# Two attentions: each bf16 part stored once and loaded in three pieces, clears on another engine, a division taken in three steps

### What does this kernel compute?

```python
x = x + _L2_attn_ref(_layernorm(x), Wq, bq, Wk, bk, Wv, bv, gamma, beta)   # "sa"
x = x + _L3_attn_ref(_layernorm(x), q_w, k_w, v_w, out_w, out_b)           # "ba"

def _L2_attn_ref(...):            # H = 8
    xn = layer_norm(x) * gamma + beta
    q, k = heads(xn @ Wq + bq), heads(xn @ Wk + bk)
    v = (xn @ Wv + bv)            # D * H columns, summed over H at the end
    p = softmax(q @ k.T / sqrt(dk))
    return (p @ v) summed over H

def _L3_attn_ref(...):            # H = 16, key blocks of 64
    for K_blk, V_blk in blocks:
        scores = Q @ K_blk.T * SCALE
        m_new = maximum(m, scores.max(-1)); corr = exp(m - m_new)
        e = exp(scores - m_new); s = e.sum(-1)
        l = s * corr + s          # as written, the old l is not carried
        out = out * corr + e @ V_blk
    return (out / l) @ out_w.T + out_b
```

### What does the change do?

Each part is stored once, so DRAM holds 3 blocks a head in place of 6, with 6 stores a group in place of 12. A load of a stack is three transfers, each taking the first one, two or three parts of the head, so that the rows pair up to the same six products. In ba the copy for the row scores (partitions 0 up) is loaded three heads ahead once the row scores of the head in that buffer are done, and the copy for the key scores (partitions 64 up) two heads ahead as before, under a semaphore of its own. The clears move from GpSimd to the start of ScalarE's layer norm; the reduction of the value weights moves on VectorE to behind the norm's statistics. The bias of v is made once and added by VectorE where v is copied. Projections write other PSUM banks. In ba the negated maximum is one reduce over all 16 blocks, and the reduce over 15 blocks follows it; the division's three operations stand between row maxima, one at a time (two and one in sa).

```diff
-def layer_norm(k, tag, twice=False, affine=None, affine_in=None, place=None):
+def layer_norm(k, tag, twice=False, affine=None, affine_in=None, place=None, first_scalar=None, second_vector=None):
...
+        if second_vector is not None:
+            second_vector(v)
...
+        if first_scalar is not None:
+            first_scalar(a)
...
-    order = {"q": (0, 0, 0, 1, 1, 2), "k": (0, 1, 2, 0, 1, 0)}
+    windows = {"q": (3, 1, 2), "k": (2, 3, 1)}
...
-    stk = {n: nc.dram_tensor(f"{tag}_{n}stk", (N, KR, S), BF16, kind="Internal").ap() for n in "qk"}
+    stk = {n: nc.dram_tensor(f"{tag}_{n}stk", (N, 3 * HD, S), BF16, kind="Internal").ap() for n in "qk"}
...
+    def clear(a):
+        c_ = Chain(a, a_own)
+
+        def fill(tile, value):
+            c_.do(nc.scalar.activation(tile, k.mhalf[0:tile.shape[0], 0:1].to_broadcast(list(tile.shape)), ACT.Identity, scale=-2.0 * value))
+
+        for g in range(3):
+            fill(qs[g][:, :], 0.0)
+            fill(ks[g][:, :], 1.0)
+            fill(vh[g][:, :, :].rearrange("p n e -> p (n e)"), 0.0)
+        fill(vall[:, :, :, :].rearrange("p n t e -> p (n t) e")[:, :, HD], 0.0 if blocked else 1.0)
+        c_.sync()
+        if blocked:
+            fill(vall[P - BLOCK:P, :, NTB - 1, HD], 1.0)
+        c_.restart()
+        a.sem_inc(ready, 1)
+
+    def weights(v):
+        c_ = Chain(v, own)
+        v.wait_ge(w_in, 16 * n_w)
+        if not blocked:
+            c_.do(nc.vector.tensor_reduce(w["v"][:, :], wv_full[:, :, :], AXX, ALU.add))
+            c_.do(nc.vector.tensor_reduce(bv_row[:, :], bv_full[:, :, :], AXX, ALU.add))
+        c_.do(nc.vector.memset(den[:, :], 0.0))
+        c_.restart()
+        v.sem_inc(ready, 1)
...
-    def heads(eng, body):
+        xt = layer_norm(k, tag, twice=True, affine=(gamma_beta[:, 0:1], gamma_beta[:, 1:2]), affine_in=(aff_in, 16),
+                        first_scalar=clear, second_vector=weights)
+
+    def heads(eng, body, fewer=0):
         for c in range(first_heads):
             body(Head(0, c), c)
-        with eng.Fori(0, rounds) as i:
+        with eng.Fori(0, rounds - fewer) as i:
             for c in range(first_heads, first_heads + 3):
                 body(Head(i, c), None)
-        for c in range(N - last_heads, N):
+        for c in range(N - last_heads - 3 * fewer, N):
...
-                    for blk, part in enumerate(order[n]):
-                        dst = stk[n][bass.ds(i * H, H), blk * HD:(blk + 1) * HD, g * GT:(g + 1) * GT]
+                    for part in range(3):
+                        dst = stk[n][bass.ds(i * H, H), part * HD:(part + 1) * HD, g * GT:(g + 1) * GT]
                         s.dma_start(dst, parts[n][g][:, part, :]).then_inc(stored[g], 16)
         for g in range(2):
-            s.wait_ge(stored[g], B * 12 * 16 + 1)
+            s.wait_ge(stored[g], B * 6 * 16 + 1)
...
-        def load(n):
+        def load(n, at, landed):
             b = n.c % 3
             for t_, dst in (("q", qs), ("k", ks)):
-                src = stk[t_][bass.ds(n.of(1), 1), :, :].rearrange("n r s -> (n r) s")
-                for at in copies:
-                    s.dma_start(dst[b][at:at + KR, :], src).then_inc(loaded[b], 16)
+                row = at
+                for parts_ in windows[t_]:
+                    src = stk[t_][bass.ds(n.of(1), 1), 0:parts_ * HD, :].rearrange("n r s -> (n r) s")
+                    s.dma_start(dst[b][row:row + parts_ * HD, :], src).then_inc(landed[b], 16)
+                    row += parts_ * HD
...
-                load(n.at(2))
+                load(n.at(2), K0, key_loaded if blocked else loaded)
+            if blocked and (c is None or c < N - 3):
+                for z in range(2):
+                    s.wait_ge(rows_in[z], n.of(4, 4))
+                k.plain(s)
+                load(n.at(3), 0, loaded)
             if c is None or c < N - 1:
                 maxima(n.at(1))
 
-        load(Head(0, 0))
-        load(Head(0, 1))
+        load(Head(0, 0), 0, loaded)
+        load(Head(0, 1), 0, loaded)
+        if blocked:
+            load(Head(0, 2), 0, loaded)
+            load(Head(0, 0), K0, key_loaded)
+            load(Head(0, 1), K0, key_loaded)
         maxima(Head(0, 0))
-        heads(s, body)
+        heads(s, body, fewer=1 if blocked else 0)
...
-            t.wait_ge(xt[g], NG // 2 + 1)
+        if not blocked:
+            nc.tensor.matmul(bank(7)[:, 0:P], k.ones_row[:, :], bv_row[:, :], start=True, stop=True).then_inc(bias_out, 1)
         for i in range(B):
             for g in range(2):
+                t.wait_ge(xt[g], i + 2)
                 t.wait_ge(rest_in[g], i + 1)
                 t.wait_ge(v_in[g], i + 1)
+                if not blocked and i == 0 and g == 1:
+                    t.wait_ge(bias_in, 1)
                 cols = k.XT[:, i * S + g * GT:i * S + (g + 1) * GT]
                 for z, n in enumerate("qk"):
-                    nc.tensor.matmul(bank(3 * g + z), w[n][:, :], cols, start=True, stop=True)
-                if not blocked:
-                    for m in range(GROUP):
-                        nc.tensor.matmul(bank(3 * g + 2)[:, m * P:(m + 1) * P], k.ones_row[:, :], bv_row[:, :], start=m == 0, stop=False,
-                                         skip_group_check=True)
+                    nc.tensor.matmul(bank(2 + 3 * g + z), w[n][:, :], cols, start=True, stop=True)
                 for m in range(GROUP):
-                    last = nc.tensor.matmul(bank(3 * g + 2)[:, m * P:(m + 1) * P], k.XT[:, i * S + g * GT + m * P:i * S + g * GT + (m + 1) * P], w["v"][:, :],
-                                            start=blocked and m == 0, stop=True, skip_group_check=True)
+                    last = nc.tensor.matmul(bank(4 + 3 * g)[:, m * P:(m + 1) * P], k.XT[:, i * S + g * GT + m * P:i * S + g * GT + (m + 1) * P], w["v"][:, :],
+                                            start=m == 0, stop=True, skip_group_check=True)
                 last.then_inc(projected[g], 1)
...
+                        t.wait_ge(key_loaded[n.c % 3], n.third(96, 96))
...
-        for g in range(3):
-            c_.do(nc.gpsimd.memset(qs[g][:, :], 0.0))
-            c_.do(nc.gpsimd.memset(vh[g][:, :, :], 0.0))
-            c_.do(nc.gpsimd.memset(ks[g][:, :], 1.0))
-        c_.do(nc.gpsimd.memset(vall[:, :, :, HD], 0.0 if blocked else 1.0))
-        c_.sync()
-        if blocked:
-            c_.step(nc.gpsimd.memset(vall[P - BLOCK:P, :, NTB - 1, HD], 1.0))
-        c_.restart()
-        p.sem_inc(ready, 1)
+        p.wait_ge(ready, 2)
...
+            v.wait_ge(bias_out, 1)
+            c_.step(nc.vector.tensor_copy(bv_all[:, :], bank(7)[:, 0:P]))
+            c_.restart()
+            v.sem_inc(bias_in, 1)
...
-                nc.vector.tensor_copy(dst, src).then_inc(v_in[g], 1)
+                if blocked:
+                    nc.vector.tensor_copy(dst, src).then_inc(v_in[g], 1)
+                else:
+                    more = bv_all[:, :].rearrange("p (h e) -> p h e", h=H).unsqueeze(2).to_broadcast([P, H, GROUP, HD])
+                    nc.vector.tensor_tensor(dst, src, more, ALU.add).then_inc(v_in[g], 1)
...
-            c_.step(nc.vector.tensor_reduce(prev[g][:, :], blockmax[g][:, :, 0:NBL - 1], AXX, ALU.min))
-            c_.restart()
-            nc.vector.tensor_tensor(negmax[g][:, :], prev[g][:, :], blockmax[g][:, :, NBL - 1], ALU.min).then_inc(neg_in, 1)
-
-        def finish(n):
+            nc.vector.tensor_reduce(negmax[g][:, :], blockmax[g][:, :, :], AXX, ALU.min).then_inc(neg_in, 1)
+            nc.vector.tensor_reduce(prev[g][:, :], blockmax[g][:, :, 0:NBL - 1], AXX, ALU.min).then_inc(prev_in, 1)
+
+        def denominator(n):
             g = n.c % 3
-            osum = oS[g]
             v.wait_ge(out_read, n.of(1, 1))
             if blocked:
                 v.wait_ge(corr_in, n.of(1, 1))
                 k.plain(v)
-                c_.step(nc.vector.scalar_tensor_tensor(den[:, :], corr[g][:, :], 1.0, osum[:, :, HD], ALU.add, ALU.mult))
-                c_.step(nc.vector.reciprocal(recip[:, :], den[:, :]))
-                dst = O[:, :].rearrange("p (r c) -> p r c", r=NTB)[:, :, bass.ds(n.of(HD), HD)]
-            else:
-                if n.c >= 3:
-                    v.wait_ge(added, n.of(1, -1))
+                c_.do(nc.vector.scalar_tensor_tensor(den[:, :], corr[g][:, :], 1.0, oS[g][:, :, HD], ALU.add, ALU.mult))
+            elif n.c >= 3:
+                v.wait_ge(added, n.of(1, -1))
                 k.plain(v)
-                c_.step(nc.vector.reciprocal(recip[:, :], osum[:, :, HD]))
-                dst = onorm[g][:, :, :]
-            c_.step(nc.vector.tensor_tensor(dst, osum[:, :, 0:HD], recip[:, :].unsqueeze(2).to_broadcast([P, NTB, HD]), ALU.mult))
+
+        def inverse(n):
+            c_.sync() if blocked else None
+            c_.do(nc.vector.reciprocal(recip[:, :], den[:, :] if blocked else oS[n.c % 3][:, :, HD]))
+
+        def finish(n):
+            g = n.c % 3
```

(74 more changed lines are left out.)

### Where does the old version spend its time?

The page is one execution under the profiler, slowest core; times in us unless marked ns, Lnnn a source line. Parts: engine busy times, 40 slices in busy tenths (PEclk is TensorE's granted clock), DMA queues, the critical chain, the costliest instruction groups (busy, mean ns, idle before and its releaser), DMA issues.

```text
span 2743.4 us, 62971 instructions
## 1 busy us (share of the span) xinstructions
PE 2112.5 (77%) x20059; PEld 1193.6 (44%) x20122; DVE 1858.5 (68%) x3795; ACT 1309.6 (48%) x2717; POOL 507.1 (18%) x941
## 2 busy tenths in 40 slices
PE   4449858788888686649999964558999999999746
PEld 2336544477777352324444433313333333333434
DVE  4856655555555558448888855368999999998371
ACT  4311105433333120317777753237777777777322
POOL 4312330134444200201111111001111111111003
PEclk9655557799999879659999986669999999999676
DMA  2332210000000000231111100521111111111001
GB/s 65 75 101 65 83 38 0 7 0 0 0 0 0 9 0 8 89 116 36 34 30 35 35 4 3 138 76 36 35 35 35 35 35 35 35 35 29 19 0 31
DMA packets 146724, 99.03 MB, mean 36 GB/s; under 512 B 61150, under 2 KB 126055, under 8 KB 146602
## 3 DMA queue, kind: packets, MB, share of 16 engines
q1 hardware_dynamic: 146602, 97.37, 13.3%
HBM read 56.88 MB, written 39.85 MB: 35 GB/s over the span
## 4 chain that ended last, share of the span: by engine, by line
PE 46%; DVE 30%; issue 9%; SPq 5%; ACT 5%; POOL 2%; DMA 2%; DVEq 1%; POOLq 0%; ACTq 0%; another core or an unknown queue 0%; PEldq 0%
DVE ba_blockmax L2285 10%; PE psum L2049 8%; PE psum L2071 8%; PE psum L2060 6%; SPq L1986 4%; DVE X L1281 2%; PE psum L405 1%; PE psum L645 1%; DVE dn_arena L925 1%; ACT tt_sg L1634 1%; DVE tt_aT L1689 1%; PE psum L634 1%; PE psum L668 1%; PE psum L1596 1%; PE psum L1605 1%
## 5 line engine op out<-in xcount | busy, mean ns | idle before, releaser
L2285 DVE TENSOR_REDUCE ba_blockmax<-psum 128x16 f32<-128x1024 f32 x512 | 599.6, 1221 | 49.5 <-PE psum L2049 22.9
L2151 ACT ACTIVATE ba_pt<-psum 128x512 f32<-128x512 f32 x1024 | 551.5, 599 | 134.3 <-PE psum L2060 120.0
L2049 PE MATMUL psum<-ba_ks,ba_qs 64*128 64x512 bf16 x1024 | 343.6, 416 | 105.1 <-DVE ba_blockmax L2285 66.0
L2287 DVE TENSOR_REDUCE sa_negmax<-psum 128x1 f32<-128x1024 f32 x256 | 301.7, 1220 | 84.7 <-PE psum L2049 84.0
L2151 ACT ACTIVATE sa_pt<-psum 128x512 f32<-128x512 f32 x512 | 268.1, 601 | 121.1 <-DMA dn_pst<-dn_arena 64.3
L2060 PE MATMUL psum<-ba_qs,ba_ks 64*128 64x512 bf16 x1024 | 314.9, 380 | 1.2 <-DMA ba_qs<-ba_mparts 0.8
L2071 PE MATMUL psum<-ba_pt,ba_vh 128*32 128x256 f32 x4096 | 314.6, 390 | 0.1
L2049 PEld LDWEIGHTS psum<-ba_ks,ba_qs 64*128 64x128 bf16 x1024 | 115.3, 148 | 296.5 <-issue 293.8
L2049 PE MATMUL psum<-sa_ks,sa_qs 96*128 96x512 bf16 x512 | 205.8, 407 | 37.5 <-DMA sa_ks<-sa_kstk 30.4
L2060 PE MATMUL psum<-sa_qs,sa_ks 128*128 128x512 bf16 x449 | 170.0, 382 | 1.8 <-ACT sa_pt L2151 1.6
L2071 PEld LDWEIGHTS psum<-ba_pt,ba_vh 128*32 128x32 f32 x4096 | 92.3, 108 | 147.3 <-issue 139.4
(11 more groups left out here) (479 smaller groups left out, 3997.5 us busy)
## 6 DMA issues: line engine op xcount, KB each, us to landing
ba_qs<-ba_qstk SPq DMA_DIRECT2D x128, 96.0 KB, 2.1
ba_ks<-ba_kstk SPq DMA_DIRECT2D x128, 96.0 KB, 2.2
sa_qstk<-sa_pq SPq DMA_DIRECT2D x48, 128.0 KB
sa_kstk<-sa_pk SPq DMA_DIRECT2D x48, 128.0 KB
sa_qs<-sa_qstk SPq DMA_DIRECT2D x32, 192.0 KB, 2.6
sa_ks<-sa_kstk SPq DMA_DIRECT2D x32, 192.0 KB, 2.7
ba_qstk<-ba_pq SPq DMA_DIRECT2D x48, 128.0 KB, 2.3
ba_kstk<-ba_pk SPq DMA_DIRECT2D x48, 128.0 KB, 2.3
```

The costliest lines, as they stand in the source:

```text
L2049: last = nc.tensor.matmul(bank(2 * slot + h), qs[b][0:KP, :].rearrange("p (a r) -> p r a", r=NTB)[:, r, :], ks[b][0:KP, h * HALF:(h + 1) * ...
L2151: nc.scalar.activation(pt[x_][:, :, h * P:(h + 1) * P].rearrange("p j (a m) -> p j a m", m=2), bank(4 + slot).rearrange("p (a j m) -> p j ...
L2285: ins = nc.vector.tensor_reduce(blockmax[g][:, r, :], src.rearrange("p (n s) -> p n s", s=BLOCK), AXX, ALU.max, negate=True)
L2287: ins = nc.vector.tensor_reduce(negmax[g][:, r:r + 1], src, AXX, ALU.max, negate=True)
```

### What were the times without the change?

| what | number |
|---|---|
| median of three runs | 2738.13 us |
| the profiled execution: its time, its span | 2745.53 us, 2743.4 us |
| busy share: TensorE, VectorE, ScalarE, GpSimd | 77%, 68%, 48%, 18% |
| SyncE's store issues of both attentions (L1986) on the chain that ended last | 4% of the span |
| mean granted TensorE clock over the span | 0.847 |
| period of a ba head in the middle of the loop (division at 2209.53 and again at 2220.81) | 11.28 us |
| the division of one ba head, from the start of its first operation (2209.53) to the next row maximum (2210.63) | 1.10 us |
| load of a ba stack (96 KB), issue to landing | 2.1 to 2.2 us |
| load of an sa stack (192 KB), issue to landing | 2.6 to 2.7 us |

### Faster or slower?

The edit saved 3.0% of the run time.

The changed kernel takes 2658.05 us (median of four runs, 2652.45 to 2667.58), against 2742.70 us for the kernel before in its four runs. The ratio is 0.9698, with a 95% interval of 0.9651 to 0.9745: 84.65 us less. The profiled execution has a span of 2650.7 us and a mean granted TensorE clock of 0.858.

What follows compares the result with a forecast made beforehand. SyncE's stores were taken to bound the store stages, VectorE the second attention's heads, TensorE the first's. The sum was 2738 - 31 - 26 (store stages) - 16 (second attention's heads) = 2665 us, range 2640 to 2695.

Steps and rivals of the forecast that it cites:

- the store stages: Split and store stage of each attention: 40 to 46 us in place of 74.6 and 69, about 31 and 26 us less.
- the second attention's heads: 64 heads of the blocked attention, period 11.28 us set by VectorE: 0.25 us a head likely, 16 us less.
- the split's own 5.0 to 5.9 us a group: Store stage with 48 stores: the ScalarE and VectorE chain sets 5.0 to 5.9 us for each of seven more groups.
- The clears and the bias reduction: Ahead of the stores: both leave the path for some 4 us together, about as much given back by the first loads.
- the first loads: First loads of the stacks, in more pieces: give back about the some 4 us won by clears and bias reduction.
- The division and the maximum: VectorE, second attention: minimum's 0.21 us wait goes, spreading the division hides about 0.14 us; 0.1 to 0.4 us a head.
- The first attention's heads: Heads of the first attention: bound by TensorE, so they gain nothing.
- Loading row stacks a head sooner: Row stack loads of the second attention: removes no wait that the trace shows.
- The way to a slower end: SyncE's fifteen issues a head at 0.78 us: 12.7 us a head, 90 us more against 57 saved, 2771 us; chance 0.03.

### Why was the prediction right, and where it missed?

The forecast was 2665 us, by 57 us from the store stages and 16 us from the second attention's heads; 2658.05 us was measured, and the attentions lost 85.2 us in place of 73. The main cause is as forecast: each part is stored once, so SyncE issues 48 stores an attention in place of 96, with half the bytes. With the six-block stores put back alone the kernel took 2708.47 us, 50.4 more. The sum was close in part because its misses went both ways.

- **The store stages: right in kind, a little too large.** Forecast were 31 and 26 us less; the stages went from 78.15 to 51.42 us and from 71.11 to 45.96, so 26.7 and 25.2 less. The step that was off is that only the split's own 5.0 to 5.9 us a group would be left. In the first attention two groups take 12.9 us, because ScalarE waits (3.45 us in one turn) until the six stores of a buffer have landed. Issue, landing and split are in one ring there, and the landing was left out. In the second the same ring takes 11.4 us for two groups, within the forecast.
- **The clears and the bias reduction: the largest miss in kind.** They were put at some 4 us together, and said to be given back by the first loads. From the norm's first operation to the first store the attentions lost 5.87 and 6.57 us, and the first loads took back 0.9 us in the first attention and nothing in the second. With the clears back on GpSimd these ways grew by 5.2 and 7.3 us again. The step that failed is this term of the sum, nothing in all, where 12.4 us were gained and 0.9 given back. The clears had not only kept GpSimd busy, they had also stopped VectorE: its normalising operations of 0.34 us last up to 1.13 us beside them in the kernel before, a median of 478 ns in the first attention and 406 in the second, and 2.3 us of each gain lie there. A second part was in no term of the sum: the first group's projections, which start the split, took 5.88 and 5.69 us before at a granted clock of 0.74 and 0.51, and 3.09 and 3.05 us after at 1.00. The eight bias matmuls that left them in the first attention had 1.15 us. With the clears back on GpSimd those of the first attention took 5.70 us at 0.53 again. So about a third of the gain ahead of the stores is TensorE's clock, an estimate (2.8 - 1.15 + 2.6 of 12.4 us); that its pauses for VectorE held it down is the likely way and not shown alone.
- **The division and the maximum: right in kind, too small.** 0.25 us a head was taken; 0.371 was measured (11.366 to 10.995), and 27.0 us over the 64 heads, of which 2.9 us come from two early waits for the maxima that are gone (why they went wasn't tested). With the division together alone a head takes 11.316 us, with the maximum in two steps alone 11.276, with both 11.347. The step that failed is the adding up of VectorE's waits. Spreading the division was said to hide 0.14 us of its 1.10; it costs VectorE 0.65 us now (the three row maxima around it start over 4.11 us, where undisturbed ones take 3.46), as its operations fit almost without loss between row maxima. And VectorE's time isn't the only limit. There are two loops: VectorE's own time, and the way from the maximum over GpSimd and its transfer to the start of TensorE's next head. Putting either part back gives back three quarters or more of the gain, so the two parts bring it only together.
- **The first attention's heads gain nothing: they lost.** They became 0.163 us longer each, 5.1 us in all, and with the division together again they take 11.993 us, as before. There TensorE sets the pace and VectorE idles 0.5 to 0.75 us between pairs of row maxima. The two operations used to lie in one such pause; now the last one stands between the two row maxima of a pair, and pushes back the second. That it is the place of the division is shown; the picture of the pairs is read from the timelines.
- **Loading row stacks a head sooner removes no wait: right.** With the row stacks loaded two heads ahead again, a head of the second attention takes 11.001 us in place of 10.995.
- **The way to a slower end didn't come.** The fear was that SyncE's fifteen issues a head, twelve pieces of loads and three of maxima, would fill more than a head; they were priced like stores, at 0.78 us. The pieces of a load cost 0.36 to 0.43 us each (three in 1.09 to 1.30), the maxima 0.59, so a head has about 6.6 us of issues within 11.

### What carries over to other kernels?

Count the transfers of a queue that issues them one after another: here half as many stores of the same size gave 50 us, and what is left then is a ring that includes the landing. Before spreading an engine's small operations, look at which engine sets the pace: the same edit gave 0.32 us a head where VectorE did, and cost 0.16 where TensorE did and the operations had lain in a pause. When two loops are nearly equal, a shortening of one shows its worth only with the other shortened too, so test parts by taking them back one at a time and together. When a stage starts sooner than the freed waits explain, look at the granted clock of its first work.

### What did the runs show of the hardware that was not expected?

GpSimd's clears stop VectorE's float32 scaling from SBUF to SBUF. In the kernel before, 24 such operations, 16 of them beside the clears of the first attention, had a median of 478 ns and a maximum of 1126; once ScalarE cleared, the median was 341 ns and the maximum 347. With the clears put back, one lasted 7324 ns, as long as the whole row of clears behind one another (7.4 us), so the wait wasn't over after one GpSimd instruction there. ScalarE's clears of the 128x1024 tiles took 1.04 us each, beside VectorE's statistics, and those kept their 3.19 us for sixteen.

The Trainium skill, "SBUF — State Buffer", section "Who interferes with whom", says that VectorE shares one pair of SBUF ports with GpSimd, that scaling operations can enter a mode which needs it, and that the one who comes second is blocked for the whole instruction of the other. The traces agree with the block (0.34 to 1.13 us beside clears of 0.45 to 1.09 us); the 7.3 us are longer than any one instruction, and there the measurement decides. The same section says that ScalarE waits for nobody; the clears on it, 1.04 us for each large tile, show no sign against that.
